# DLRM tower: tile-by-tile order, one-sample products in column quarters, and row copies shared by two engines

## The edit

- A product is now one sample: 26 weight columns by 27 columns. The four samples of a group write PSUM partitions 0, 32, 64 and 96 onwards, so no block is computed that isn't used. A tile has 128 such matmuls instead of 32.
- A part is 16 samples of each quarter in one PSUM bank, and there are two parts a tile in place of four; four banks are used in turn. A copy of `spread` takes 26 x 64 elements instead of 26 x 32, the one to `side` 10 x 160 instead of 10 x 80, and there are half as many.
- TensorE finishes a tile (products, layers 1 to 3) before the products of the next. The transposes of the next tile stand between the layers, the last group of them after layer 3. ScalarE's and VectorE's programs follow that order.
- The copies of transposed rows to `xt` go to ScalarE for even steps and to VectorE for odd ones. `xt` has no padding fields and another order of axes, so its zero fill is gone.
- In the lookup stage the second unit's load goes ahead of the dense rows' load, the dense rows are transposed after unit 1, five warming matmuls before them are left out, and VectorE makes the low parts of a unit one unit earlier.

```diff
-WARM_AGAIN = 5
...
-    GB = 4
-    MG = P - (Q - NF + 1)
-    PARTS = 4
+    PARTS = 2
     PART = Q // PARTS
-    PB = PART // GB
+    STEPS = 2 * PARTS
+    BANKS = 4
...
-        xt = sb("xt", [P, TILES, Q, NQ, Q])
+        xt = sb("xt", [P, TILES, NQ, Q, NF])
...
-        ps_g = ctx.enter_context(nc.psum_tensor("ps_g", [P, 2, PB, 512], F32))
+        ps_g = ctx.enter_context(nc.psum_tensor("ps_g", [P, 2, 2, 512], F32))
...
+        def turned_in(t):
+
+            return range(max(UNITS, 1 + (t + 1) * NG), 1 + (t + 2) * NG)
...
+        def ps_part(t, part):
+            n = (PARTS * t + part) % BANKS
+            return ps_g[:, n // 2, n % 2, 0:PART * NF]
+
         def spread(copy, t, part, j, signal):
 
             s0 = Q * j + PART * part
-            block_j = ps_g[Q * j:Q * j + NF - 1, part % 2, :, 0:GB * NQ * NF].rearrange("p k (s c) -> p c k s", s=GB)
-            block_j = block_j[:, NF * j:NF * j + NF]
+            block_j = ps_part(t, part)[Q * j:Q * j + NF - 1].rearrange("p (s g) -> p g s", g=NF)
             for q in range(NQ):
-                copy(gram[Q * q:Q * q + NF - 1, t % 2, :, s0:s0 + PART].rearrange("p c (k s) -> p c k s", s=GB),
-                     block_j[0:NF - 1, G0 + q::NQ])
-            last = copy(side[:, t % 2, :, s0:s0 + PART].rearrange("p c (k s) -> p c k s", s=GB),
-                        block_j[0:MOVED, 1:1 + MOVED])
+                copy(gram[Q * q:Q * q + NF - 1, t % 2, :, s0:s0 + PART], block_j[:, G0 + q::NQ])
+            last = copy(side[:, t % 2, :, s0:s0 + PART], block_j[0:MOVED, 1:1 + MOVED])
             last.then_inc(signal, 1)
...
+            def to_xt(step):
+                t, g = divmod(step - 1, NG)
+                a, b = GROUPS[g]
+                dve.wait_ge(transposed, step + 1)
+                dve.tensor_copy(xt[:, t, :, :, 1 + a:1 + b].rearrange("p j s f -> p f j s"),
+                                ps_t[:, step % 2, 0:b - a].rearrange("p f (j s) -> p f j s", j=NQ)
+                                ).then_inc(xt_odd, 1)
...
-                table_rest(u)
+                if u + 1 < UNITS:
+                    table_rest(u + 1)
                 for c in range(first, end):
                     mask(k, c)
-                if u == 1:
-                    dve.memset(xt[:].rearrange("p t s j f -> p (t s j) f")[:, :, NF:Q], 0.0)
+                if (u - 1) % 2:
+                    to_xt(u - 1)
+                if u == 3:
                     dve.memset(gram[:], 1.0).then_inc(pads_ready, 1)
...
+            to_xt(UNITS - 1)
             for t in range(TILES):
                 for part in range(PARTS):
-                    dve.wait_ge(gram_done, PARTS * t + part + 1)
-
-                    if t >= 2 and part == 0:
-                        dve.wait_ge(h1_done, t - 1)
-                    for j in (0, 1):
-                        spread(dve.tensor_copy, t, part, j, gram_dve)
+                    spread_part(t, part)
+                if t < TILES - 1:
+                    for step in turned_in(t):
+                        if step % 2:
+                            to_xt(step)
...
+                    if u == 1:
+                        act.wait_ge(transposed, 1)
+                        act.copy(dense_t[:], ps_t[:, 0])
+                        for t in range(TILES):
+                            last = act.copy(xt[:, t, :, :, 0],
+                                            ps_t[:, 0, t].rearrange("p (j s) -> p j s", j=NQ))
+                        last.then_inc(xt_even, 1)
                     picked_to_xt(u // 2)
-                if u in TURN_AFTER:
-                    to_xt(*divmod(TURN_AFTER[u], NG))
+                elif u:
+                    to_xt(u)
...
             for t in range(TILES):
-                last_tile = t == TILES - 1
-                done = EARLY if t == 0 else 0
-                spread_part(t, 0)
-                if t:
-                    relu1(t - 1)
-                spread_part(t, 1)
-                if t and not last_tile:
-                    relu2(t - 1)
-                spread_part(t, 2)
-                if not last_tile and done < 1:
-                    to_xt(t + 1, 0)
-                spread_part(t, 3)
-                if last_tile:
-                    relu2(t - 1)
-                    keep_y(t - 1)
-                else:
-                    for g in range(max(done, 1), 3):
-                        to_xt(t + 1, g)
-                    if t:
-                        keep_y(t - 1)
-                    for g in range(3, NG):
-                        to_xt(t + 1, g)
+                for part in range(PARTS):
+                    spread_part(t, part)
+                if t < TILES - 1:
+                    turns = turned_in(t)
+                    for step in turns[:-2]:
+                        if step % 2 == 0:
+                            to_xt(step)
+                    relu1(t)
+                    if turns[-2] % 2 == 0:
+                        to_xt(turns[-2])
+                    relu2(t)
+                    keep_y(t)
+                    if turns[-1] % 2 == 0:
+                        to_xt(turns[-1])
...
-            for i in range(WARM_AGAIN):
-                pe.matmul(ps_g[:, 0, 0, 0:P], ident[:], ident[:], start=True, stop=True)
-            pe.wait_ge(dense_in, 16)
-            for t in range(TILES):
-                last = pe.transpose(ps_t[:, 0, t], dense_sb[:, t], ident[:])
-            last.then_inc(transposed, 1)
+            pe.wait_ge(pick_ids_act, 3)
+            spread_ids(6)
+            spread_ids(7)
...
+            def products(t, step):
+
+                part, half = divmod(step, 2)
                 before = PARTS * t + part
 
-                if part == 0:
-                    pe.wait_ge(xt_ready, 1 + (t + 1) * NG)
-
-                if before == 0:
+                if step == 0:
+                    pe.wait_ge(xt_even, (t + 1) * NG // 2 + 1)
+                    pe.wait_ge(xt_odd, ((t + 1) * NG + 1) // 2)
+
+                if t == 0 and step == 0:
                     pe.wait_ge(pads_ready, 1)
                     pe.wait_ge(picked_ready, PAIRS)
-                if before == 1:
+                if t == 1 and step == 0:
 
                     pe.wait_ge(picked_ready, PAIRS + 1)
-                if before >= 2:
-
-                    pe.wait_ge(gram_dve, 2 * (before - 1))
-                    pe.wait_ge(gram_act, 2 * (before - 1))
-                for i in range(PART):
-                    s = part * PART + i
-                    c = (i % GB) * NQ * NF
-                    last = pe.matmul(ps_g[0:MG, part % 2, i // GB, c:c + NQ * NF],
-                                     xt[:, t, s].rearrange("p j f -> p (j f)")[:, 0:MG], xt[:, t, s, :, 0:NF],
-                                     start=True, stop=True)
-                last.then_inc(gram_done, 1)
+                if before >= BANKS and half == 0:
+
+                    pe.wait_ge(gram_dve, 2 * (before - BANKS + 1))
+                    pe.wait_ge(gram_act, 2 * (before - BANKS + 1))
+                for i in range(PART // 2):
+                    s = PART // 2 * half + i
+                    for j in range(NQ):
+                        fields = xt[:, t, j, PART * part + s]
+                        last = pe.matmul(ps_part(t, part)[Q * j:Q * j + NF - 1, s * NF:(s + 1) * NF],
+                                         fields[:, 0:NF - 1], fields, start=True, stop=True)
+                if half:
+                    last.then_inc(gram_done, 1)
...
-                if first == 0:
-                    pe.wait_ge(gram_dve, 2 * PARTS * (t + 1))
-                    pe.wait_ge(gram_act, 2 * PARTS * (t + 1))
-                    if t:
-                        pe.wait_ge(h1_ready, t)
+                if first == 0 and t:
+                    pe.wait_ge(h1_ready, t)
 
                 for i in range(first, end):
                     if i == 0:
@@ -583,6 +600,9 @@
                         c = (PC - 1, *range(PC - 1))[i - 1]
                         w, x = w1_sb[:, c], gram[:, t % 2, c]
 
+                    if i == 1:
+                        pe.wait_ge(gram_dve, 2 * PARTS * (t + 1))
+                        pe.wait_ge(gram_act, 2 * PARTS * (t + 1))
                     if i == 2:
...
+                if u == 1:
+                    pe.wait_ge(dense_in, 16)
+                    for t in range(TILES):
+                        last = pe.transpose(ps_t[:, 0, t], dense_sb[:, t], ident[:])
+                    last.then_inc(transposed, 1)
                 if u in TURN_AFTER:
-                    t, g = divmod(TURN_AFTER[u], NG)
-                    turn(t, g, g + 1)
-            products(0, 0)
+                    turn(u)
+
             for t in range(TILES):
                 last_tile = t == TILES - 1
-                done = EARLY if t == 0 else 0
-                if t:
-
-                    layer1(t - 1, 2, PC + 1)
-                products(t, 1)
-                if t and not last_tile:
-                    layer2(t - 1)
-                products(t, 2)
```

(129 more changed lines are left out.)

## The program it belongs to

```python
e = jnp.stack([tbl_0[ids[:, 0]], ..., tbl_25[ids[:, 25]]], axis=1)      # 512 x 26 x 128
combined = jnp.concatenate([dense[:, None, :], e], axis=1)              # 512 x 27 x 128
inter = jnp.einsum('bfd,bgd->bfg', combined, combined)
z = jnp.concatenate([dense, inter[:, iu0, iu1]], axis=1)                # pairs f < g
h = jnp.concatenate([z, dense], axis=1)                                 # 607 columns
h = jnp.maximum(h @ W_top1 + b_top1, 0.0)                               # 607 x 512
h = jnp.maximum(h @ W_top2 + b_top2, 0.0)                               # 512 x 256
y = h @ W_top3                                                          # 256 x 1
```

## The kernel as it stood

| | before |
|---|---|
| measured, median of 3 | 126.66 us (126.33 to 128.96) |
| the profiled execution | 126.69 us |
| its span | 124.9 us |
| granted TensorE clock, mean | 0.986 |
| TensorE matmul busy | 107.3 us (86%) |
| TensorE weight loads busy | 93.9 us (75%) |
| ScalarE busy | 81.5 us (65%) |
| GpSimd busy | 74.5 us (60%) |
| VectorE busy | 66.0 us (53%) |

### One profiled run, no edit

The page is one execution under the profiler, slowest core; times in us unless marked ns, Lnnn a source line. Parts: engine busy times, 40 slices in busy tenths (PEclk is TensorE's granted clock), DMA queues, the critical chain, the costliest instruction groups (busy, mean ns, idle before and its releaser), DMA issues.

```text
span 124.9 us, 2147 instructions
## 1 busy us (share of the span) xinstructions
PE 107.3 (86%) x726; PEld 93.9 (75%) x726; DVE 66.0 (53%) x206; ACT 81.5 (65%) x232; POOL 74.5 (60%) x81
## 2 busy tenths in 40 slices
PE   5999659799999998893899995899986399898693
PEld 5698347588888887793899993799984299897591
DVE  1493389999969930698033675042583005693011
ACT  4534498789798935999634779944789627684020
POOL 2787878978787777777777777777777300001000
PEclk9999976999999999999999999999999999999999
DMA  1899844168993121212221212221212200000000
GB/s 46 237 277 305 225 135 131 70 167 192 349 383 104 50 58 42 66 47 63 57 65 42 68 42 63 57 65 47 66 42 66 58 5 0 0 0 7 15 0 1
DMA packets 7417, 11.58 MB, mean 93 GB/s; under 512 B 2293, under 2 KB 3477, under 8 KB 7406
## 3 DMA queue, kind: packets, MB, share of 16 engines
q1 hardware_dynamic: 5070, 6.72, 18.2%
q0 software_dynamic: 2336, 4.73, 13.8%
HBM read 11.23 MB, written 0.00 MB: 90 GB/s over the span
## 4 chain that ended last, share of the span: by engine, by line
POOL 58%; issue 18%; PE 10%; DMA 5%; DVE 5%; SPq 1%; ACT 0%
POOL rows L238 58%; DVE gram L266 4%; PE ps L592 3%; PE ps_g L563 3%; PE ps_g L592 2%; DMA rows<-tbl,ids_sb 2%; PE ps_g L609 2%; DMA gram<-side 2%; DMA ids_sb<-ids 1%; SPq L183 1%; DVE side L268 1%; PE ps_t L541 0%; SPq L188 0%; PE ps L622 0%; DVE h L339 0%
## 5 line engine op out<-in xcount | busy, mean ns | idle before, releaser
L238 POOL DMA_INDIRECT rows<-tbl,ids_sb x72 | 73.1, 1015 | 23.2 <-issue 21.3
L266 DVE COPY gram<-ps_g 26x32 f32<-26x32 f32 x128 | 23.4, 182 | 37.6 <-PE ps_g L563 35.4
L563 PE MATMUL ps_g<-xt 128*122 128x108 f32 x256 | 30.0, 272 | 1.9 <-ACT side L268 0.6
L266 ACT COPY gram<-ps_g 26x32 f32<-26x32 f32 x128 | 22.7, 178 | 13.0 <-PE ps_g L563 11.2
L563 PEld LDWEIGHTS ps_g<-xt 128*122 128x122 f32 x256 | 28.4, 187 | 3.0 <-DVE side L268 1.6
L526 PE MATMUL ps_g<-masks,table_hi 125*128 125x512 f32 x56 | 23.4, 418 | 3.6 <-DVE masks L287 3.6
L528 PE MATMUL ps_g<-masks,table_lo 125*128 125x512 f32 x56 | 22.8, 407 | 0.0
L382 ACT COPY xt<-ps_t 128x512 f32<-128x512 f32 (+1 forms) x20 | 18.9, 985 | 3.9 <-PE ps_t L541 3.8
L287 DVE TENSOR_SCALAR masks<-pick_ids,row_no 125x1024 fp32r<-125x1024 f32 x28 | 19.7, 756 | 0.1
L526 PEld LDWEIGHTS ps_g<-masks,table_hi 125*128 125x128 f32 x56 | 11.1, 198 | 6.4 <-issue 4.2
L541 PE MATMUL ps_t<-ident,rows 128*128 128x128 f32 x72 | 11.2, 275 | 3.5 <-DMA rows<-tbl,ids_sb 1.8
(11 more groups left out here) (54 smaller groups left out, 84.8 us busy)
## 6 DMA issues: line engine op xcount, KB each, us to landing
table<-tbl SPq DMA_DIRECT2D x16, 224.0 KB
rows<-tbl,ids_sb POOLq DMA_INDIRECT x72, 2.6
w_sb<-w_pairs SPq DMA_DIRECT2D x1, 1024.0 KB, 8.6
h<-w_dense SPq DMA_DIRECT2D x1, 512.0 KB, 5.4
w_sb<-w SPq DMA_DIRECT2D x1, 512.0 KB, 8.9
table<-tbl SPq DMA_DIRECT2D x16, 26.0 KB
dense_sb<-dense SPq DMA_DIRECT2D x1, 256.0 KB, 4.1
gram<-side SPq DMA_DIRECT2D x12, 15.0 KB
```

Source lines behind the costliest of these rows:

```text
L238: pool.indirect_dma_start(out=rows[:, step % RING, f - a, :], out_offset=None, in_=tables[f], in_offset=bass.IndirectOffsetOnAxis(ap=ids_s ...
L266: copy(gram[Q * q:Q * q + NF - 1, t % 2, :, s0:s0 + PART].rearrange("p c (k s) -> p c k s", s=GB), block_j[0:NF - 1, G0 + q::NQ])
L563: last = pe.matmul(ps_g[0:MG, part % 2, i // GB, c:c + NQ * NF], xt[:, t, s].rearrange("p j f -> p (j f)")[:, 0:MG], xt[:, t, s, :, 0:NF], ...
```

## Expected

Bound: TensorE's work for tiles 0 to 3, then the last tile's end chain. From 48.8 us at 22.0 a tile, tile 3 begins at 114.8; adding 7.2, 2.5, 3.5 and 7.9 gives span 135.9; forecast 136 us, 80% between 126 and 145.

## Measured

The kernel now needs 9.3% more time.

| | before | after |
|---|---|---|
| measured, median, 4 runs each on one chip | 127.8 us (126.3 to 129.0) | 139.6 us (137.8 to 140.5) |
| ratio | | 1.093, 95% interval 1.078 to 1.107 |
| span of the profiled execution | 124.9 us | 138.7 us |
| granted TensorE clock, mean | 0.986 | 0.914 |
| TensorE matmul busy | 107.3 us | 100.8 us |

Every engine but GpSimd has less to do, and the kernel is 9% slower. The profiled execution took 140.5 us, one of the two slower of the four (137.8, 138.6, 140.5, 140.5), so its parts sum to about 1 us more than the median.

A forecast was written before the change was run, and what follows sets the result against it.

The forecast's parts named there:

- the order: Whole kernel: each tile runs alone, so the wait for short-row moves is no longer hidden; 22.0 us a tile.
- the products of the four tiles: TensorE, tiles 0 to 3: a tile's 256 product records take 7.2 us, against 7.1 for 64 before.
- layer 1's last 24 matmuls: TensorE, after each tile's moves: layer 1's last 24 records take 2.8 us.
- Waits laid open, once a tile: After each tile's products: 2.5 us copies, 4.3 moves, 2.8 layer 1, 5.2 relus, later layers and last turn; 14.8 in all.
- Period of a tile: TensorE, tile by tile: 14.8 us after the products, with the products 22.0 us a tile.
- Nothing is won: TensorE products: pitch falls from 111 to about 28 ns, but four times the records give 7.2 us a tile against 7.1.
- the rival: TensorE products: four output quarters overlap, 2 us a tile instead of 7.2, total 123 us; faster by over 2% given 0.12.
- Copies of the products cheaper: VectorE and ScalarE: a sixteen-sample part costs an engine about 2.5 us, a tile 5.0 instead of 8.3.
- The clock: TensorE: idle gaps may lower the clock and add to the time; no size given.
- Start of tile 0: TensorE: tile 0's products start at 48.8 us, the start taken from the profile before.
- From the start of tile 3 to the end: Last tile, from 114.8 us: 7.2 products, 2.5 copies, 3.5 for three moves and an unchanged 7.9 to the end.
- From span to measured time: Whole kernel: a span of 135.9 us was taken as about 137 measured.

## Afterwards

### Why the prediction was right, and where it was not

The main cause of the 13 us is the order: each tile now runs its products, copies, moves and three layers alone. With that order alone put into the kernel before, it took 144.5 us against 126.6 in the runs beside it; with the old order put back into the changed kernel, it took 125.6 us against 139.6. The forecast of 136 us (126 to 145, slower with 0.75) named this cause, and 139.6 lies inside its range. That the middle lies so near is in part luck, as terms that were off cancelled: the products of the four tiles took 8.2 us less than forecast, while tile 0 began 3.3 us later and layer 1's last 24 matmuls took 5.9 us more in four tiles.

- **Waits laid open, once a tile: right.** The forecast had 2.5 us for the last part's copies, 4.3 for the four moves, and 5.2 for relus, layers 2 and 3 and the last transposes. Measured in tile 0: 57.7 to 60.2, 60.2 to 64.5, 69.1 to 74.3. Leaving the moves and the wait for them out brought tile 0 from 22.2 to 16.7 us and the kernel to 123.1. In tile 2 the moves took longer, 5.4 us from the end of the copies to the 24 matmuls.
- **Period of a tile, forecast 22.0 us: right in sum, not in parts.** Measured 22.2, 20.6 and 22.8. In tile 0 the products took 5.2 us for a forecast of 7.2, and layer 1's last 24 matmuls 4.6 for 2.8.
- **"Nothing is won" by the one-sample products: wrong.** The forecast took the pitch of a load as falling with its columns, to 28 ns, and had 7.2 us a tile. Measured were 167 records in 2.21 us, 13 ns each. The 24 matmuls of 128 columns in 2.94 us make 0.96 ns a column, by which 27 columns alone would take 26 ns; by this estimate matmuls on the four quarters of the array do overlap, which had been kept for the rival. A tile's products lasted 4.6 to 5.5 us, with one hole of 1.2 to 2.0 us in each included, and not the 2 us of that rival. The Trainium skill, page "TensorE: Matmul & The Clock Gate", section "Part 3: Packing small matmuls — row/col tiling", says that matmuls at different tile positions of the array run concurrently, and that outputs at PSUM partitions 32j give the column positions; this trace's 13 ns a record agrees. The Trainium skill, section "Back-to-back issue gap" of the same page, gives, for matmuls one behind the other, an issue floor of about 25 ns at 1 to 64 columns; here the records came twice as fast, and the measurement decides.
- **Copies of the products cheaper, 5.0 us a tile instead of 8.3: right** (2.5 us for each of a tile's two parts measured).
- **The clock: named, not priced.** The forecast said that idle gaps may lower TensorE's granted clock and put nothing in the sum. TensorE idles 2.3 to 3.2 us before layer 1's last 24 matmuls of each tile, and those took 4.6, 2.9, 4.3 and 5.3 us instead of 2.9, at a granted clock down to 0.53 in the last tile's stretch. With unused matmuls in the gaps they ran at a clock of 1.00, and the kernel took 132.7 us, 7 us less. This is not the order's alone: with the old order put back into the changed kernel, the 24 matmuls of tile 0 took 4.97 us at 0.57.
- **Start of tile 0, forecast 48.8 us as before: wrong, 52.1.** The new lookup stage was taken as neutral. VectorE made the low parts one unit early, waited 6.5 us in all for ScalarE, and held the masks back. With the low parts made in their own unit again the products started at 44.6 and the kernel took 132.8 us.
- **From the start of tile 3 to the end, forecast 21.1 us: 21.0 measured,** again by two errors: products 2.6 us shorter, and 2.4 us more in the last 24 matmuls. From span to measured time the forecast added 1.1 us; it was 1.8 in the kernel before (124.9 to 126.7).

The savings of the new products and copies show little even in the old order: with it the changed kernel was 1.0% faster than before (0.3 to 1.8%), since TensorE then waited 7.7 us for gathered rows. The gathers set the start of the last tile, as they had in the kernel before, where GpSimd's work was 58% of the chain that ended last. The granted clock was lower too, 0.50 around those waits (95.7 to 103.6 us). The savings of the single runs don't add up: the wait for the moves and the clock lost behind it are partly the same microseconds.

### What to carry to other kernels

Before an interleaved order of stages is made sequential, list what each stage waits for and ask what runs in that time; a chain of copy, DMA of small blocks and relu is worth its full length once for each tile when nothing does, and TensorE's clock may fall on top. A piece of work moved earlier in an in-order engine's program must be ready as early, or all behind it waits: here one lookahead step cost 6.7 us. Small matmuls that write separate 32-partition quarters can be counted well below the pitch of full ones (13 ns a record against 111 here), but look for holes in their instruction stream.

### What the runs showed of the hardware that was not expected

- Float32 matmuls of 26 x 27 columns in four quarters in turn had a pitch of 13 ns a record, against 111 ns for 122 x 108; one record of load takes 105 ns, so many are in flight at once.
- The products have a hole in each tile, 1.2 to 2.0 us and 6.5 us in all, in which TensorE waits for nothing that the profile shows. (The profile's sum of such waits has a fifth, 0.8 us before tile 2, but VectorE's last copy to `xt` ran in it.) The queue kind "instruction" moved 12 packets in the changed kernel and 6 in the kernel before, for 1484 and 726 matmul records: one for some 120 matmuls and their loads in both. The holes keep to places in TensorE's program. Counted in matmul records they lie 381, 251 and 379 apart, near 3, 2 and 3 times 126. With the unused matmuls added, 28 to 36 records a tile, they lie 381, 379 and 379 apart, and the hole in tile 1 comes 36 records sooner, as tile 0 had 36 more:

```profile
74.32 3.48 PE L583 MATMUL ps_g<-xt 128*26 128x27 f32 x222 [0.75 <-ACT xt L408]
78.99 0.66 PE L583 MATMUL ps_g<-xt 128*26 128x27 f32 x34 [1.19 <-issue]
```

```profile
71.57 2.60 PE L583 MATMUL ps_g<-xt 128*26 128x27 f32 x186 [0.75 <-ACT xt L408]
75.33 1.02 PE L583 MATMUL ps_g<-xt 128*26 128x27 f32 x70 [1.17 <-issue]
```

The first pair is the changed kernel, the second the one with unused matmuls. In the last tile of the changed kernel (117 to 123 us) nothing else moved than two such packets:

```profile
DMA  0000000000000400000000000000000000000300
...
q8 instruction: 2, 0.03, 2.1%
```

One packet falls at 119.0 us, and the hole runs from 119.5 to 121.5. All this points at TensorE's own code as what it waits for, and stays an inference: the other packet, at 122.6 us, has no such hole behind it, and no run changed how the code is loaded.
- The clock does not fall after every such gap: after 2.25 us of idle in tile 1 the 24 matmuls took 2.94 us, after 2.7 us in tile 0 4.57 us. In the kernel before with the tile-by-tile order alone the times were 2.95, 5.49, 4.29 and 2.95 us, after 2.74, 3.02, 2.49 and 1.46 us of idle.
